# Gated experts: the gates as four row groups, spread by small products

## The diff under test

The logits are computed with the 32-padded gate weights held still and the tokens of a chunk moving, each chunk into its own 32 rows of one bank, then copied and transposed. The first two up products are issued before those transposes. The routing writes its gates into a cleared tile, 32 columns for each token tile, so that four 128x128 transposes turn them; token tile t of a chunk then lies in rows 32t to 32t+7. The gates are spread, for a whole chunk at once, by 16 products of 32 rows and 128 columns, four row groups into four banks. The up and down products go chunk by chunk with the up product two blocks ahead. The multiply reads its gates from four banks.

```diff
@@ -1324,61 +1326,85 @@
                 return per["de"][:, at:at + TILES]
             return per["de"][:, at:at + TILES * EXPERTS].rearrange("p (t e) -> p t e", e=EXPERTS)
 
-        def gate_t(g):
-            return per["e1"][0:EXPERTS, g * CH:(g + 1) * CH]
-
-        def en(i, g, j):
-            return i * (G * GC) + (g // 2) * (2 * GC) + j * 2 + g % 2 + 1
+        def gates_wide():
+            return per["e2"][:, 0:CH]
+
+        def scores_t():
+            return per["e2"][:, CH:2 * CH]
+
+        def gates_t():
+            return per["e1"][:, 0:CH]
+
+        def hidden_(n):
+            return flat(("m0", "m1")[n % 2], n // 2 % 2)
+
+        def en(i, n):
+            return i * (G * GC) + n + 1
 
         def moe_tensor(pe, i):
-            pe.wait_ge(x_ready, ev(i, "n4", G - 1))
-            for g in range(G):
-                for t in range(CH // P):
-                    at = (g * (CH // P) + t) * EXPERTS
-                    m = nc.tensor.matmul(banks[6][:, at:at + EXPERTS], x_(g)[:, P * t:P * t + P], W("m_gate"),
-                                         start=True, stop=True)
+            def up(n):
+                if n >= 2:
+                    pe.wait_ge(e_gelu, en(i, n - 2))
+                j = n % GC
+                nc.tensor.matmul(banks[n % 2][:, :], W("m_w1")[:, P * j:P * j + P], x_(n // GC),
+                                 start=True, stop=True).then_inc(e_up, 1)
+
+            def down(n):
+                g, j = n // GC, n % GC
+                pe.wait_ge(e_gated, en(i, n))
+                if j == 0 and g >= 2:
+                    pe.wait_ge(x_ready, ev(i, "moe", g - 2))
+                m = nc.tensor.matmul(banks[2 + g % 2][:, :], W("m_w2")[:, P * j:P * j + P], hidden_(n),
+                                     start=(j == 0), stop=(j == GC - 1))
+                if j == GC - 1:
+                    m.then_inc(e_down, 1)
+
+            def spread_gates(g):
+                for j in range(GC):
+                    for t in range(4):
+                        m = nc.tensor.matmul(banks[4 + t][:, P * j:P * j + P],
+                                             W("m_sel")[32 * t:32 * t + 32, P * j:P * j + P],
+                                             gates_t()[32 * t:32 * t + 32, P * g:P * g + P],
+                                             start=True, stop=True, tile_position=(32 * t, 0))
+                m.then_inc(e_gate, 1)
+
+            for g in range(G):
+                pe.wait_ge(x_ready, ev(i, "n4", g))
+                m = nc.tensor.matmul(banks[4][32 * g:32 * g + 32, :], W("m_gate"), x_(g), start=True, stop=True,
+                                     tile_position=(0, 32 * g))
+            m.then_inc(g_scored, 1)
+            up(0)
+            up(1)
+            pe.wait_ge(scores_copied, i + 1)
+            for t in range(4):
+                m = nc.tensor.transpose(banks[7][:, P * t:P * t + P], scores_t()[:, P * t:P * t + P], W("ident"))
             m.then_inc(g_logits, 1)
             pe.wait_ge(route_step, i * ROUTE_STEPS + ROUTE_STEPS)
             for g in range(G):
-                for t in range(CH // P):
-                    m = nc.tensor.transpose(banks[g][0:EXPERTS, P * t:P * t + P], route("gates")[:, g * (CH // P) + t, :],
-                                            W("ident"))
-                m.then_inc(g_turned, 1)
-            for gg in range(0, G, 2):
-                for j in range(GC + 1):
-                    for g in (gg, gg + 1):
-                        h = g % 2
-                        if j < GC:
-                            if j == 0 and gg == 0:
-                                pe.wait_ge(gt_copied, i * G + G)
-                            elif j >= 1:
-                                pe.wait_ge(e_gated, en(i, g, j - 1))
-                            nc.tensor.matmul(banks[h][:, :], W("m_w1")[:, P * j:P * j + P], x_(g),
-                                             start=True, stop=True).then_inc(e_up, 1)
-                            nc.tensor.matmul(banks[2 + h][:, :], W("m_sel")[0:EXPERTS, P * j:P * j + P], gate_t(g),
-                                             start=True, stop=True).then_inc(e_gate, 1)
-                    for g in (gg, gg + 1):
-                        h = g % 2
-                        if j >= 1:
-                            if j == 1 and gg:
-                                pe.wait_ge(x_ready, ev(i, "moe", g - 2))
-                            pe.wait_ge(e_gated, en(i, g, j - 1))
-                            m = nc.tensor.matmul(banks[4 + h][:, :], W("m_w2")[:, P * (j - 1):P * j],
-                                                 flat(("m0", "m1")[(j - 1) % 2], g), start=(j == 1), stop=(j == GC))
-                            if j == GC:
-                                m.then_inc(e_down, 1)
+                m = nc.tensor.transpose(banks[3][:, P * g:P * g + P], gates_wide()[:, P * g:P * g + P], W("ident"))
+            m.then_inc(g_turned, 1)
+            pe.wait_ge(gt_copied, i + 1)
+            spread_gates(0)
+            for n in range(2, G * GC + 2):
+                if n < G * GC:
+                    up(n)
+                down(n - 2)
+                if (n - 2) % GC == GC - 1 and n < G * GC:
+                    spread_gates(n // GC)
 
         def moe_scalar(act, i):
+            act.wait_ge(g_scored, i + 1)
+            nc.scalar.activation(scores_t(), banks[4][:, :], ACT.Copy).then_inc(scores_copied, 1)
             act.wait_ge(route_step, i * ROUTE_STEPS + GAP_STEP)
             nc.scalar.activation(route("gap"), route("gap"), ACT.Exp).then_inc(gap_exp, 1)
-            for g in range(G):
-                act.wait_ge(g_turned, i * G + g + 1)
-                nc.scalar.activation(gate_t(g), banks[g][0:EXPERTS, :], ACT.Copy).then_inc(gt_copied, 1)
-            for gg in range(0, G, 2):
-                for j in range(GC):
-                    for g in (gg, gg + 1):
-                        act.wait_ge(e_up, en(i, g, j))
-                        nc.scalar.activation(flat(("m0", "m1")[j % 2], g), banks[g % 2][:, :], ACT.Gelu).then_inc(e_gelu, 1)
+            for n in range(G * GC):
+                if n == 2:
+                    act.wait_ge(g_turned, i + 1)
+                    nc.scalar.activation(gates_t(), banks[3][:, :], ACT.Copy).then_inc(gt_copied, 1)
+                act.wait_ge(e_up, en(i, n))
+                if n >= 4:
+                    act.wait_ge(e_gated, en(i, n - 4))
+                nc.scalar.activation(hidden_(n), banks[n % 2][:, :], ACT.Gelu).then_inc(e_gelu, 1)
             act.preload_act_table_set("natural_log_exp_and_others")
 
         def moe_vector(dve, i):
@@ -1396,8 +1422,9 @@
                 return W(name).unsqueeze(1).to_broadcast([P, TILES, EXPERTS])
 
             v = nc.vector
+            v.memset(gates_wide(), 0.0).then_inc(gates_cleared, 1)
             dve.wait_ge(g_logits, i + 1)
-            logits = banks[6][:, 0:TILES * EXPERTS].rearrange("p (t e) -> p t e", e=EXPERTS)
+            logits = banks[7][:, :].rearrange("p (t e) -> p t e", e=32)[:, :, 0:EXPERTS]
             step(v.tensor_tensor(route("l"), logits, every("m_gbias"), ALU.add))
             for l, m, eq, cand, i_, hot in (("l", "m1", "eq", "cand", "i1", "one1"),
                                             ("l2", "m2", "eq2", "cand2", "i2", "one2")):
@@ -1417,19 +1444,22 @@
             step(v.tensor_tensor(route("w2"), route("w1"), route("gap"), ALU.mult))
             step(v.tensor_tensor(route("g1"), route("one1"), wide("w1"), ALU.mult))
             step(v.tensor_tensor(route("g2"), route("one2"), wide("w2"), ALU.mult))
-            step(v.tensor_tensor(route("gates"), route("g1"), route("g2"), ALU.add))
+            dve.wait_ge(gates_cleared, i + 1)
+            by_place = "p (t g) e -> p t g e"
+            step(v.tensor_tensor(gates_wide().rearrange("p (g t e) -> p t g e", g=G, t=4)[:, :, :, 0:EXPERTS],
+                                 route("g1").rearrange(by_place, g=G), route("g2").rearrange(by_place, g=G), ALU.add))
             assert count[0] == ROUTE_STEPS
-            for gg in range(0, G, 2):
+            for g in range(G):
                 for j in range(GC):
-                    for g in (gg, gg + 1):
-                        b = flat(("m0", "m1")[j % 2], g)
-                        dve.wait_ge(e_gelu, en(i, g, j))
-                        dve.wait_ge(e_gate, en(i, g, j))
-                        v.tensor_tensor(b, b, banks[2 + g % 2][:, :], ALU.mult).then_inc(e_gated, 1)
-                for g in (gg, gg + 1):
-                    dve.wait_ge(e_down, i * G + g + 1)
-                    v.scalar_tensor_tensor(x_(g), banks[4 + g % 2][:, :], MOE_SCALE, x_(g),
-                                           ALU.mult, ALU.add).then_inc(x_ready, 1)
+                    n = g * GC + j
+                    dve.wait_ge(e_gelu, en(i, n))
+                    dve.wait_ge(e_gate, i * G + g + 1)
+                    h = hidden_(n).rearrange("p (t n) -> p t n", t=4)
```

(15 more changed lines are left out.)

## What the kernel has to compute

```python
def _L1_ffn_ref(x, Wg, bg, W1, W2):
    ...
    xf = x.reshape(-1, D)
    logits = xf @ Wg.T + bg
    top_gates, top_idx = jax.lax.top_k(logits, K)
    top_gates = jax.nn.softmax(top_gates, axis=-1)
    h = jax.nn.gelu(jnp.einsum('nd,erd->enr', xf, W1), approximate=False)
    eout = SCALING * jnp.einsum('enr,edr->ned', h, W2)
    sel = jnp.take_along_axis(eout, top_idx[:, :, None], axis=1)
    out = jnp.sum(top_gates[:, :, None] * sel, axis=1)
    return out.reshape(orig_shape)
```

## Where the time went without the edit

| | |
|---|---|
| time, median of 3 | 2053.62 us (2049.35 to 2053.72) |
| profiled execution | 2046.35 us, span 2044.5 us |
| PE busy | 1706.8 us (83%) |
| DVE busy | 1277.2 us (62%) |
| ACT busy | 1158.8 us (57%) |
| chain that ended last | PE 50%, DVE 23%, issue 13%, ACT 10% |
| mean granted TensorE clock | 0.917 |

### Its profile

The page is one execution under the profiler, slowest core; times in us unless marked ns, Lnnn a source line. Parts: engine busy times, 40 slices in busy tenths (PEclk is TensorE's granted clock), DMA queues, the critical chain, the costliest instruction groups (busy, mean ns, idle before and its releaser), DMA issues.

```text
span 2044.5 us, 26164 instructions
## 1 busy us (share of the span) xinstructions
PE 1706.8 (83%) x9096; PEld 802.1 (39%) x9096; DVE 1277.2 (62%) x2069; ACT 1158.8 (57%) x1934; POOL 160.2 (8%) x116
## 2 busy tenths in 40 slices
PE   3888887876999977788888786999997787968888
PEld 1333332344555532233333254555542354323532
DVE  5898894795344445889885596444436495227922
ACT  3777775355677753677766355577763454144522
POOL 0000000560000000000000372000000020001100
PEclk8999998897999997899998899899997998789969
DMA  3000000000000002000000000000000100020000
GB/s 140 1 17 15 3 1 0 1 2 1 1 1 1 1 31 86 1 17 0 17 1 0 0 2 2 1 1 1 1 21 26 56 2 1 0 83 1 2 0 21
DMA packets 9201, 28.67 MB, mean 14 GB/s; under 512 B 1008, under 2 KB 1136, under 8 KB 8432
## 3 DMA queue, kind: packets, MB, share of 16 engines
q1 hardware_dynamic: 9072, 26.95, 3.6%
HBM read 20.66 MB, written 6.29 MB: 13 GB/s over the span
## 4 chain that ended last, share of the span: by engine, by line
PE 50%; DVE 23%; issue 13%; ACT 10%; POOL 3%; DMA 1%; DVEq 0%; ACTq 0%; POOLq 0%; SPq 0%
PE bank L1006 7%; PE bank L281 6%; PE bank L276 5%; PE bank L882 5%; PE bank L375 4%; DVE b_m L496 3%; PE bank L884 3%; PE bank L883 3%; PE bank L1358 2%; PE bank L1356 2%; DVE b_de L840 2%; PE bank L1366 2%; PE bank L1022 2%; DVE b_mx L541 2%; ACT b_rs L291 2%
## 5 line engine op out<-in xcount | busy, mean ns | idle before, releaser
L375 PE MATMUL bank<-b_m,layer_weights 128*128 128x512 f32 x576 | 293.5, 649 | 76.0 <-DVE b_m L496 62.9
L276 PE MATMUL bank<-x,wts 128*128 128x512 f32 x288 | 164.7, 701 | 75.9 <-DVE x L587 26.6
L375 PEld LDWEIGHTS bank<-b_m,layer_weights 128*128 128x128 f32 x576 | 114.7, 205 | 244.7 <-DVE b_m L496 108.2
L1076 ACT ACTIVATE b_vs<-bank,b_de 128x512 f32<-128x512 f32 x256 | 159.0, 685 | 85.3 <-PE bank L884 85.3
L286 ACT ACTIVATE b_sq<-bank 128x512 f32<-128x512 f32 x144 | 83.3, 595 | 199.6 <-PE bank L276 199.5
L281 PE MATMUL bank<-b_sq,wts 128*128 128x512 f32 x288 | 148.8, 641 | 22.8 <-ACT b_sq L286 22.8
L1006 PE MATMUL bank<-b_vs,b_m 128*64 128x512 f32 x512 | 142.3, 632 | 0.0
L291 ACT ACTIVATE b_rs<-bank,wts 128x512 f32<-128x512 f32 x144 | 98.9, 687 | 52.3 <-PE bank L281 52.3
L276 PEld LDWEIGHTS bank<-x,wts 128*128 128x128 f32 x288 | 57.5, 216 | 168.6 <-issue 41.4
L496 DVE SCALAR_TENSOR_TENSOR b_m<-b_sq,layer_weights,b_hp 128x512 f32<-128x512 f32 x160 | 110.2, 750 | 0.0
L281 PEld LDWEIGHTS bank<-b_sq,wts 128*128 128x128 f32 x288 | 50.4, 203 | 120.6 <-ACT b_sq L286 107.1
(11 more groups left out here) (259 smaller groups left out, 3660.1 us busy)
## 6 DMA issues: line engine op xcount, KB each, us to landing
layer_weights<-layer_w SPq DMA_DIRECT2D x8, 836.5 KB, 5.6
context<-ctxT SPq DMA_DIRECT2D x4, 1024.0 KB, 9.9
wts<-w SPq DMA_DIRECT2D x1, 2921.5 KB, 9.6
x_in<-xT SPq DMA_DIRECT2D x8, 256.0 KB, 7.0
kept<-x_in SPq DMA_DIRECT2D x8, 256.0 KB, 2.2
residual<-x SPq DMA_DIRECT2D x8, 256.0 KB, 2.2
x<-residual SPq DMA_DIRECT2D x8, 256.0 KB, 3.5
x_in<-kept SPq DMA_DIRECT2D x8, 256.0 KB, 6.1
```

Source lines behind the costliest of these rows:

```text
L276: nc.tensor.matmul(A(g), W("center"), x_(g), start=True, stop=True).then_inc(centered, 1)
L375: return nc.tensor.matmul(out, lwt[l % 2][:, LW[name]:LW[name] + P], rhs, start=start, stop=stop)
L1076: nc.scalar.activation(h_(n), banks[4 + n % 3][:, :], ACT.Gelu, scale=stat("dinv", p)[:, k:k + 1]).then_inc(gelu_done, 1)
```

## Expected

The expert block's unoverlapped chain, run twice, counts in full, with TensorE setting the pace in the expert section. Front 4.6 us plus experts 8.8 give 13.4 a half, 27 in all: 2026 us, range 2009 to 2041.

## Measured

The edit saved 3.1% of the run time.

The kernel after takes 1985.57 us (median, 1984.26 to 1986.45), the kernel before 2051.48 us beside it: ratio 0.9686, 95% interval 0.9663 to 0.9709. That is 66 us faster. The forecast was 2026 us, 27 faster, with a range from 2009 to 2041: the right side, but less than half of the gain. The profiled execution took 1984.26 us, with a span of 1982.3.

A forecast was written before the change was run, and what follows sets the result against it.

The forecast's parts named there:

- Low clock kept at 12 us a half: Expert section: of 59.5 us, eight rounds would be 47.4, so about 12 us are low clock, kept after the change.
- Small products at 2.7 us a chunk: Expert section: 32 small gate passes a chunk, 4.5 us one after the other, times 0.6 for overlap; 10.8 us in all.
- 30 products at 0.93 us: Expert section: the 30 remaining products at 0.93 us each, from eight passes in 3.70 us, take 27.9 us.
- The front, 4.6 us a half: Before the experts: logits stage 4.0 us instead of 6.54, gate turning and copying 2.1 instead of 4.25; routing stays.
- The way to the other side: Expert sections: no small-product overlap, low clock throughout, 92 us against 59.5; about 2110 us at worst; slower by over 0.2%: 0.04.
- 8.8 us a half: Expert section: 50.7 us against 59.5, with the 12 us of low clock kept.

## Afterwards

### Why the side was right and the size was wrong

The main cause of the measured 66 us is that the change takes the gate products on 8 of the 128 rows out of TensorE's stream. They cost three ways: their own time (0.86 us each), a gap of 0.2 us at each change between an 8-row and a 128-row product, and a clock held at 1.2 GHz. With nothing but the rows of these products raised from 8 to 128, their number and order kept, the kernel before went from 2049.28 to 2014.36 us, ratio 0.9808 (0.9755 to 0.9861), and the expert block, which runs once for each half of the tokens, lost 35.4 us in all. That is the gap and the clock; their own time is counted below. With four 8-row products a chunk in place of the small ones, which leaves the right gates out, the kernel after took 2025.47 us, 39.9 more. The new order, chunk by chunk with the up product two blocks ahead, was not tried alone.

The account of the 61.8 us that the block lost in the two profiles, first half + second half. The expert section runs from the first product of the experts to the next norm:

| part | before | after | gain |
|---|---|---|---|
| low clock in the expert sections, length x (1 - clock) | 13.8 + 12.4 | 3.2 + 3.1 | 20 us |
| from the norm's last output to the first expert work | 16.1 + 17.0 | 11.4 + 11.4 | 10 us |
| expert sections, the rest, so as at full clock | 47.9 + 47.9 | 32.0 + 32.1 | 32 us |

The last line is, a half: 16 gate products of 0.86 us replaced by four spreads of 1.10 us, 9.4 us; changes of row count, 6.2 us; two up products gone into the routing, 1.7 us; less 1.5 us that is left over, in part small gaps around the spreads.

Point by point:

- **Low clock kept at 12 us a half: wrong, the largest miss.** The forecast kept all of it and gave no reason. It was 3 us after. The trace of the kernel before already spoke against a gap as its only source: TensorE had been busy 21.34 of 21.4 us and had stayed at 1.2 GHz, and in the first half the clock fell to 0.51 for 7 us out of a stretch without any idle time. With the same gap ahead and 128-row gate products the low clock in the experts was gone in the second half and 4 us long in the first. The price of the miss: 9 us a half, 18 to 20 in all.
- **Small products at 2.7 us a chunk: right in kind, mis-sized.** The forecast took one pass (a matmul instruction, two to a product) after another at 0.14 us and let them overlap by a factor of 0.6, read from passes on 64 rows elsewhere in the kernel. Four row groups take 1.10 us for the 32 passes of a chunk, 0.034 each; with all of them put into one group they take 3.77 us, 0.12 each. Four groups overlap 3.4 times, not 1.7 times. That is 6.4 us a half. The Trainium skill, "TensorE: Matmul & The Clock Gate", section "Measured speedup vs the span model", has 3.07 times for four row tiles of 32 rows and 512 columns; by that the 3.77 us would have been an estimated 1.23. The trace agrees in kind and goes a little further: 1.10 us, 3.4 times, here with 128 columns.
- **30 products at 0.93 us: too dear.** That was the mean of a run of eight passes with its tail; from start to start they go at 0.86 us, 2.1 us less a half.
- **The gaps between 8-row and 128-row products** were not a term of their own. They stood in the 5.93 us of a round (two up products, two gate products and two down products) and came out only because 30 products were counted without them: a round takes 5.15 us with equal rows, so four changes cost 0.8 us. The Trainium skill, "TensorEngine Tiling (Array Packing)", section "Key Properties", says that changing the tiling mode drains the engine. The trace fits that, with 1.05 us from start to start across a change and 0.86 without; that an 8-row product counts as another mode is not shown.
- **The front, 4.6 us a half: right.** From the norm's last output to the first expert work, 16.1 and 17.0 us became 11.4, 5.2 less on the mean. With the old front put back the block was 3.1 us longer a half and the kernel 9.1 us slower (1994.65 us). There the first spread began 5.8 us later after the norm (17.2 us), but the clock was back at full as it ended, and the expert section took 2.6 us less.
- **The way to the other side**, small products one behind the other and a clock low throughout, did not come: even with all of them in one row group, which leaves the gates of the other three out, the kernel took 2016.63 us, still well under before.

The terms add up: in the expert section 8.8 us a half were forecast and 25.8 measured (61.0 to 35.2 on the mean of the halves); 9 us of clock, 6.4 of small products and 2.1 of large ones are 17.5 us, against the 17.0 between them.

### What to carry to other kernels

A matmul that uses few rows of the array is not cheap because its data are small. Here it took the same time (four products of 8 rows in a row 3.63 us, 0.91 each, against 0.86 for one of 128), broke the stream on both sides (0.2 us a change) and held the clock at half for the work around it. When TensorE is busy without a break and yet shows the low clock, look at the rows of its products before blaming the gap ahead; padding with zero rows is a change of a few characters that gave 1.9% here. Packing the small products into four row groups saved most of their time as well (1.10 us in place of 3.77).

### What was not expected of the hardware

- TensorE busy 21.34 of 21.4 us stayed at 1.2 GHz when half of its up-and-gate stream had 8 rows. With 128 rows in those products it was at 2.4 GHz from the first expert product in one half and after 4 us in the other.
- The clock also fell from full, with no pause. It did so in the kernel before (0.51 for 7 us), during groups of four 8-row products in a row (four groups of six; 3.63 us each where the clock held), and once during 32 passes of 32 rows in one row group (one group of six; 3.77 us where it held). Whether the rows, the columns or the number of weight loads make the difference between the last two stays open.
- Passes of 32 rows and 128 columns in four row groups start 0.034 us apart on the mean at full clock (32 in 1.10 us), though each has a weight load of its own.
